# z's low part straight from SBUF, and a second PSUM bank for the state projections

**Profile.** How to read it: one execution, slowest core, us unless ns; L and a number is a source line. 1 busy time by engine, 2 the same in 40 slices (tenths; PEclk the granted TensorE clock), 3 DMA queues, 4 the chain that set the end, 5 groups by cost and what they waited for, 6 DMA issues and landing times.

```text
span 1277.4 us, 22263 instructions
## 1 busy us (share of the span) xinstructions
PE 1192.4 (93%) x6218; PEld 570.5 (45%) x6218; DVE 1148.5 (90%) x3129; ACT 1110.7 (87%) x1840; POOL 1111.1 (87%) x1249
## 2 busy tenths in 40 slices
PE   1888999999999999999999999999999999999963
PEld 1434444444444444444444444444444444444421
DVE  5566999999999999999999999999999999999886
ACT  4847999999999989999898999989999999899864
POOL 5677999998999999999999999999999999998862
PEclk9989999999999999999999999999999999999985
DMA  8344778887887788788887888898787788887543
GB/s 259 82 91 75 142 157 165 155 152 157 160 166 156 155 158 168 150 161 157 162 150 159 157 164 154 162 158 155 157 164 158 157 157 164 154 158 140 108 99 91
DMA packets 399020, 191.39 MB, mean 150 GB/s; under 512 B 347056, under 2 KB 347184, under 8 KB 398896
## 3 DMA queue, kind: packets, MB, share of 16 engines
q1 hardware_dynamic: 381488, 156.41, 58.5%
q0 software_dynamic: 17408, 33.56, 16.4%
HBM read 38.90 MB, written 33.55 MB: 57 GB/s over the span
## 4 chain that ended last, share of the span: by engine, by line
DVE 35%; POOL 29%; PE 15%; issue 12%; DMA 4%; ACT 3%; POOLq 0%; DVEq 0%; SPq 0%; ACTq 0%
POOL dx L834 5%; PE UU L530 5%; POOL rs L804 4%; PE YY L547 4%; PE AL L530 4%; POOL dx L841 3%; DVE FF L400 3%; POOL rs_y L849 3%; DVE st_f L417 3%; DVE YY L388 3%; DVE st_y L395 3%; DVE xt L454 3%; DVE z L380 3%; POOL WC_raw L830 3%; POOL w L823 3%
## 5 line engine op out<-in xcount | busy, mean ns | idle before, releaser
L530 PE MATMUL UU<-nT,WBT 128*128 128x512 f16 x1512 | 351.8, 383 | 9.8 <-DMA nT<-n 5.6
L547 PE MATMUL YY<-WCT,hT 128*128 128x512 f16 x1536 | 355.3, 381 | 0.0
L530 PE MATMUL AL<-nT,WaT 128*128 128x512 f16 x1536 | 352.4, 379 | 0.0
L530 PEld LDWEIGHTS UU<-nT,WBT 128*128 128x128 f16 x1512 | 148.7, 99 | 192.0 <-DVE hf L371 9.6
L530 PEld LDWEIGHTS AL<-nT,WaT 128*128 128x128 f16 x1536 | 150.3, 98 | 181.3
L804 POOL TENSOR_TENSOR rs<-ve,pw 128x4 f32<-128x4 f32 x142 | 169.5, 1194 | 57.2 <-DVE ve L447 50.4
L547 PEld LDWEIGHTS YY<-WCT,hT 128*128 128x128 f16 x1536 | 145.8, 98 | 153.6 <-issue 3.4
L845 POOL TENSOR_TENSOR hT<-hf,hT 128x512 f16<-128x512 f32 x128 | 179.1, 1399 | 12.0 <-ACT hT L710 12.0
L812 POOL TENSOR_TENSOR n<-n 128x512 f16<-128x512 f32 x128 | 173.9, 1359 | 13.1 <-ACT n L734 10.3
L834 POOL TENSOR_TENSOR dx<-dx,Dbc 128x512 f32<-128x512 f32 x128 | 162.4, 1269 | 1.8 <-ACT dx L746 1.8
L371 DVE TENSOR_TENSOR_SCAN hf<-al,hf,UU 128x512 f32<-128x512 f32 x120 | 152.5, 1271 | 0.1
(11 more groups left out here) (136 smaller groups left out, 2245.7 us busy)
## 6 DMA issues: line engine op xcount, KB each, us to landing
xt<-in_L_attn_x_dram SPq DMA_DIRECT2D x128, 256.0 KB, 3.3
dx<-bCb POOLq DMA_DIRECT2D x64, 512.0 KB, 5.6
out_dram<-ob SPq DMA_DIRECT2D x128, 256.0 KB, 3.3
nT<-n SPq DMA_TRANSPOSE x128, 3.1
zT<-z SPq DMA_TRANSPOSE x128, 3.4
qT<-q SPq DMA_TRANSPOSE x128, 4.1
hf<-in_L_attn_W_B_w_dram SPq DMA_DIRECT2D x4, 256.0 KB, 5.8
hf<-in_L_attn_W_alpha_w_dram SPq DMA_DIRECT2D x4, 256.0 KB, 6.3
```

The costliest lines, as they stand in the source:

```text
L530: last = nc.tensor.matmul(bk[:, :], WT[:, wh, c, (a % G) * P:(a % G + 1) * P], nT[:, i_par, nh, c, :], start=p == 0 and c == 0, stop=p == ...
L547: last = nc.tensor.matmul(YY[n % 2][:, :], hT[:, par, hh, c, i * P:(i + 1) * P], WCT[:, wh, c, :], start=c == 0 and hh == 0 and wh == 0, s ...
```

**Starting point.**

| what | before |
|---|---|
| median of three runs | 1284.16 us |
| the profiled execution | 1279.2 us |
| its span | 1277.4 us |
| granted TensorE clock, mean | 0.982 |
| TensorE matmuls busy (PE) | 1192.4 us, 93% |
| VectorE busy (DVE) | 1148.5 us, 90% |
| ScalarE busy (ACT) | 1110.7 us, 87% |
| GpSimd busy (POOL) | 1111.1 us, 87% |

**Reference program.**

```python
def _layernorm(x, axis=-1, eps=1e-05):
    m = jnp.mean(x, axis=axis, keepdims=True)
    v = jnp.var(x, axis=axis, keepdims=True)
    return (x - m) / jnp.sqrt(v + eps)

def _L0_attn_ref(x, W_alpha_w, W_alpha_b, W_B_w, W_B_b, W_C_w, W_C_b, D_param, ln_w, ln_b):
    residual = x
    xn = _layernorm(x, ln_w, ln_b)
    alpha = jax.nn.sigmoid(jnp.einsum('btd,nd->btn', xn, W_alpha_w) + W_alpha_b)
    u = jnp.einsum('btd,nd->btn', xn, W_B_w) + W_B_b
    h_all = _diag_scan(alpha, u)          # h[t] = alpha[t] * h[t-1] + u[t]
    y = jnp.einsum('btn,dn->btd', h_all, W_C_w) + W_C_b + D_param * residual
    return y

def _L0_ffn_ref(x, weight):
    H = jnp.asarray(_hadamard(512))
    xh = x @ H
    xq = _quantize_activations(xh)        # 4 bits, one scale for each row
    wq = _ternary_quantize_ste(weight)
    return jnp.einsum('bsi,oi->bso', xq, wq)

x = x + _layernorm(_L0_attn_ref(_layernorm(x), ...))
x = x + _layernorm(_L0_ffn_ref(_layernorm(x), weight))
```

**Modification.** ScalarE's fp32 copy of z into the bank TB is gone. VectorE computes the low part in one three-operand operation, w2 times the row's power minus the high part, reading w2 from SBUF. GpSimd, which writes w2, now waits for that operation in place of the copy. TB becomes the bank of the odd tiles' state projections, and TensorE's projection of a tile waits for the scan of two tiles before it in place of the last one.

```diff
         def state_bank(t):
-            return YY1 if t < G and t % 2 else UU
+            if t % 2 == 0:
+                return UU
+            return YY1 if t < G else TB
...
                 if live(t12):
                     wait(dve, hi2_done, t12 + 1)
-                    wait(dve, zs_done, t12 + 1)
-                    nc.vector.tensor_tensor(z16[:, t12 % 2, 1, :], TB[:, :], z16[:, t12 % 2, 0, :], ALU.subtract).then_inc(lo2_done, 1)
+                    nc.vector.scalar_tensor_tensor(out=z16[:, t12 % 2, 1, :], in0=w2[:, t12 % 2, :], scalar=rs[:, (t12 + 11) % SS, 2:3],
+                                                   in1=z16[:, t12 % 2, 0, :], op0=ALU.mult, op1=ALU.subtract).then_inc(lo2_done, 1)
...
                 if live(t5):
-                    wait(pe, scan_done, t5 - 1 if t5 < G else t5)
+                    wait(pe, scan_done, t5 - 1)
...
-                if live(t12):
-                    wait(act, bf2_done, t12 + 1)
-                    wait(act, pows_done, t12 + 11 + 1)
-                    wait(act, lo2_done, t12)
-                    nc.scalar.activation(TB[:, :], w2[:, t12 % 2, :], ACT.Copy, scale=rs[:, (t12 + 11) % SS, 2:3]).then_inc(zs_done, 1)
...
                     wait(pool, hi2_done, t11 - 1)
-                    wait(pool, zs_done, t11 - 1)
+                    wait(pool, lo2_done, t11 - 1)
```

More of the change, by code:

```diff
@@ L166, in gated_scan_ternary_block @@
          sig_done, uev_done, scan_done, hhi_done, hlo_done, dx_done, Y_done, yev_done, bny_done, aggy_done,
-         ty_done, powy_done, x1_done, shy_done, shifted_done, sqz_done, tz_done, zs_done, bf1_done,
+         ty_done, powy_done, x1_done, shy_done, shifted_done, sqz_done, tz_done, bf1_done,
          bf2_done, hi2_done, lo2_done, XH_done, amax_done, step_done, recip_done, q_done, q16_done, F_done,
@@ L174, in gated_scan_ternary_block @@
             "hhi_done", "hlo_done", "dx_done", "Y_done", "yev_done", "bny_done", "aggy_done", "ty_done",
-            "powy_done", "x1_done", "shy_done", "shifted_done", "sqz_done", "tz_done",             "zs_done", "bf1_done", "bf2_done", "hi2_done", "lo2_done", "XH_done", "amax_done", "step_done",
+            "powy_done", "x1_done", "shy_done", "shifted_done", "sqz_done", "tz_done",             "bf1_done", "bf2_done", "hi2_done", "lo2_done", "XH_done", "amax_done", "step_done",
             "recip_done", "q_done", "q16_done", "F_done", "fev_done", "bnf_done", "aggf_done", "tf_done", "shf_done",
```

**Predicted.** The prediction took TensorE to set the pace in the middle of the run. 2 us from the bank and 3.5 us from the tail, less 2 us for the longer operation, gave 1280.5 us from 1284.16, range 1271 to 1290 us.

**Effect.** The kernel now needs 2.9% more time.

The changed kernel takes 1318.76 us (median, 1318.71 to 1319.59), beside 1282.45 us for the kernel before in the same comparison. The ratio is 1.0292 with an interval of 1.0268 to 1.0317: 2.9% slower, some 36 us. The profiled execution took 1318.71 us, with a span of 1316.9 us and a mean granted clock of 0.977.

The account below looks back on a forecast made before the run.

Parts of the forecast that it names:

- That kind takes 0.742 us, so 0.06 us a tile: VectorE's subtraction, 0.681 us from PSUM, becomes a three-operand operation from SBUF at 0.742 us: 8 us over 128 tiles.
- The rival of 1291 us: VectorE's longer operation paces all tiles: 0.1 us each, 12.8 us less 5.5 us gains; chance of over 0.5% slower 0.19.
- TensorE "sets the pace": Middle of the run, 700 to 1000 us: TensorE is busy 298.14 of 300 us, and the change takes nothing from it.
- VectorE "can take this in, but barely": VectorE, busy 284.96 of 300 us with some 0.4 us a tile of waits, has room for the added 0.06 us.
- ScalarE's 88.1 us "do not come off the time": ScalarE's removed copies, 0.69 us a tile, give no gain in the middle, since ScalarE has that much to spare.
- The second bank may give 1 to 3 us: Near the start, state projections can begin one scan earlier; TensorE's wait for that scan was 2.7 us, gain 1 to 3.
- The tail gives 3 to 4 us: In the tail the removed copy lies on the path: 0.69 us less 0.06 us off each of 4 to 6 passes.

**Why the prediction was wrong.**

The forecast was 1280.5 us, 3.5 us below the time before, with a range of 1271 to 1290 us; the chip took 1318.76 us, 2.9% more than the kernel before.

**The main cause.** Before the change the VectorE subtraction read one input from PSUM and one from SBUF. Since it reads both from SBUF, it and GpSimd's operations, which read SBUF all the time, hold each other up: VectorE's operation takes 1.01 us on average in place of 0.68, and a GpSimd operation that was not touched takes 1.15 us in place of 0.73. That is 0.33 and 0.43 us a tile, 42 and 54 us over 128 tiles, and with it these two engines set the pace of the run in turn: from 700 to 1000 us TensorE's busy time fell from 298.14 to 287.56 us. With the same kind of operation and everything else of the change kept, but one input taken from PSUM, VectorE took 0.742 us, GpSimd 0.726 us and the kernel 1275.68 us: the collision costs 43.1 us. (That kernel leaves out z's low part.) The second bank is not the cause: without it the kernel took 1320.26 us.

**"That kind takes 0.742 us, so 0.06 us a tile": wrong, and the step that failed.** The price was right for the operation when nothing holds it up: in the tail, where VectorE started first, it took 0.74 us. But the row from which it was taken has an operand in PSUM (FF), and the new operation has none. The price was carried across a change of where the operands lie. The rise was 0.33 us, over five times as much, and the sum had no term at all for GpSimd, whose busy time grew by 56.6 us.

**The rival of 1291 us: the right mechanism, named and mis-sized.** It did say that a read with both operands from SBUF beside GpSimd's work could make VectorE the pacing engine. It gave 0.1 us a tile for it, and charged VectorE alone. A VectorE operation that is held up waits for the rest of a GpSimd operation of 0.73 us, and the next GpSimd operation then waits for VectorE. An estimate from rows of the kernel before would have bounded this: GpSimd's neighbouring operation lasts 727 ns and a three-operand one of VectorE 742 ns, so each could lose up to about that much a tile; even 0.3 us on 128 tiles is 38 us, far outside a range of 19 us. The rival's 1291 us lay 1 us beyond the range and 28 us below what came.

**TensorE "sets the pace": right for the kernel before, not for the changed one.** TensorE had 298.14 of 300 us in the stretch from 700 to 1000 us. The forecast kept it as the limit after the change, and so the longer VectorE operation was to cost only 2 us in all.

**VectorE "can take this in, but barely": right for 0.06 us, wrong as a measure of room.** With the operation at 0.742 us the kernel was 0.5% faster than the one before and not slower. But the 0.4 us a tile in which VectorE waits are not free time, since a part of them are waits for GpSimd, and GpSimd's are for VectorE: GpSimd computes the powers that VectorE's next operation needs, and VectorE feeds GpSimd's. Added to the kernel with one input from PSUM, a further VectorE operation of 31.8 us in all, 0.25 us a tile and so within those 0.4 us, cost 24.9 us. A further GpSimd operation of 50.7 us cost 20.0 us, and VectorE's wait for GpSimd's power rose from 15.6 to 44.7 us with it. Neither engine had room for its part, so the collision's 34.0 us on VectorE and 56.7 us on GpSimd could cost 43.1 us.

**ScalarE's 88.1 us "do not come off the time": right.** ScalarE's busy time fell by 77.6 us and the time rose. Where the copy was missing and there was no collision, the kernel with the one bank took 1278.48 us against 1282.29 us before: 3.8 us, not 88.

**"The second bank may give 1 to 3 us": not refuted, at most that.** TensorE's one wait for the scan, 2.7 us, went away. With the collision in place the kernel took 1320.26 us without the bank and 1318.76 us with it; without the collision 1278.48 and 1275.68 us. Both differences lie within what the runs scatter, so whether the bank gives its 1 to 3 us stays open.

**"The tail gives 3 to 4 us": too much, and then lost.** Where the collision was absent, the stretch from the start of TensorE's last projection to the end shrank from 68.9 to 67.0 us, 1.9 us. The forecast took 0.69 us less 0.06 us off each of 4 to 6 passes, which is 2.5 to 3.8 us. There were four passes, and each became about 0.5 us shorter, 2.1 in place of 2.6 us: ScalarE's copy did leave the chain, but three of VectorE's own operations ahead of the subtraction (0.66, 0.75 and 0.61 us) took its place. In the changed kernel the tail is 69.4 us, and nothing is left of it.

**What to carry to other kernels.**

Before an operand of a VectorE instruction moves from PSUM to SBUF, look at what is left. If both tensor inputs are then in SBUF and GpSimd is busy with operations that read SBUF beside it, price the move on both engines, and bound it by the length of GpSimd's neighbouring operation. A PSUM copy by an engine with time to spare can be the cheaper way to feed VectorE: here the kernel with the copy, 0.69 us a tile of ScalarE, took 1282.45 us and the one without it 1318.76 us. Idle time of an engine that waits for its partner in a loop is not room: 0.25 us a tile put into 0.4 us of VectorE's waits cost 24.9 us. And a duration is only good for an instruction whose operands lie in the same memories as in the row that it was read from.

**What the hardware showed that was not expected.**

- One VectorE operation a tile with both inputs in SBUF met GpSimd's stream of operations and was held up by 0.27 us (742 to 1010 ns), and it held GpSimd up by 0.43 us (727 to 1153 ns): together 0.69 us, near its own undisturbed length of 0.74 us. In 120 of 128 tiles it got its turn between two back-to-back operations of GpSimd, so neither engine was kept out for long, but nearly every tile paid on both sides.
- A held-up operation is not put off as a whole: in those 120 tiles VectorE's ended 0.55 us after GpSimd's and GpSimd's next 0.59 us after VectorE's, on average, 0.19 and 0.14 us less than their whole 0.74 and 0.73 us. Some of the work at its start seems to be done while it waits; that is read from the timeline, and no run tested it.
- TensorE's stall showed up at another place than the cause: its wait for the transposed q grew from 14.9 to 48.5 us and fell back to 18.9 us once VectorE read one input from PSUM.
